# A decoder layer on one core: self values of four heads side by side, a final sum on two engines, a new order of the first batch

## The diff under test

1. Self values: the order of heads is made such that four heads in a row lie in four different groups of 32 rows; the values of four heads are issued together, at slots 3, 5, 7 and 9, ahead of the scores of that slot.
2. Combine: of each round's four tiles, two are summed on TensorE in PSUM (identity times the shared part, then four diagonal matrices of gates times the gathered rows), two on VectorE. The 32 diagonals are built on VectorE between the steps of the experts, in the weights' space of cross attention. The final scaling goes from VectorE to ScalarE.
3. First batch: input and the weights of the lines are loaded first and by themselves; the norms of the first batch are taken with a square root on ScalarE and a reciprocal on VectorE in place of GpSimd's power; the signed masks are made on ScalarE in place of VectorE; the keys of cross attention of batch 0 (which wait for the last of twelve weight loads) move into the first pass, after slots 2 and 4.

```diff
-HEAD = [8 * a + 4 * b + 2 * c + d for a in range(2) for b in range(2) for d in range(2) for c in range(2)]
+PAIR = [4 * a + 2 * b + d for a in range(2) for d in range(2) for b in range(2)]
+HEAD = [4 * (q // 2) + 2 * f + q % 2 for q in PAIR for f in range(2)]
...
-        return ([("gl", 0), ("proj", 0), ("proj", 1), ("take_gl", 0), ("lines", 0), ("lines", 1), ("lines", 2), ("norms", 0),
-                 ("take_proj", 0), ("take_proj", 1), ("vproj", 0)] + [("keys", c) for c in range(2)] +
-                [("take_v", 0), ("outer", 0), ("outer", 1), ("stage", 0), ("moment", 0), ("take_moment", 0),
-                 ("moment", 1), ("take_moment", 1)])
+        return [("gl", 0), ("vproj", 0), ("take_gl", 0), ("lines", 0), ("lines", 1), ("lines", 2), ("norms", 0), ("prep", 0),
+                ("take_v", 0), ("proj", 0), ("outer", 0), ("outer", 1), ("stage", 0), ("take_proj", 0), ("moment", 0),
+                ("take_moment", 0), ("proj", 1), ("take_proj", 1), ("moment", 1), ("take_moment", 1), ("prep", 1)]
...
+        if not cross_part:
+            steps += {2: [("keys", 0)], 4: [("keys", 1)]}.get(n, [])
...
+            sp.dma_start(xp[:, :, 1:T + 1], xT[0, :, :].rearrange("(k p) t -> p k t", p=P)).then_inc(xt_loaded, 16)
+            sp.dma_start(wall_s[:, :, 768:1024], wall[:, 768:1024].rearrange("(k p) n -> p k n", p=P)).then_inc(lines_in, 16)
...
-            pe.wait_ge(loaded, 16 * 3)
-            pe.wait_ge(prepared, 5)
+            pe.wait_ge(lines_in, 16)
+            pe.wait_ge(setup, 1)
...
-                    for m in (n, n + 1):
+                    for m in range(n, n + 4):
                         (vec_took if m % 2 else act_took)("pt", m)
...
-                        for m in (n, n + 1):
+                        for m in range(n, n + 4):
                             h = HEAD[m]
                             rows = slice(h % 8 // 2 * 32, h % 8 // 2 * 32 + 32)
                             mm = pe.matmul(o[rows, cols], v[:, j, h, :], pt[:, m % RING, src],
                                            start=(j == 0 and h % 2 == 0), stop=(j == 1 and h % 2 == 1))
...
+                        if n >= 3 and n % 2:
+                            values(2 * n - 6)
                         if n < PAIRS:
                             scores(n)
...
-                        if n >= 2:
-                            values(2 * n - 4)
...
+            for n in range(DT):
+                t = pe_tile(n)
+                pe.wait_ge(gathered[t % (2 * NC)], 16 * (t // (2 * NC)) + 16)
+                pe.matmul(bank[n][:, 0:D], ident, base_flat[:, t * D:(t + 1) * D], start=True, stop=False)
+                for i in range(K):
+                    mm = pe.matmul(bank[n][:, 0:D], diag[n * K + i], gr[t % (2 * NC)][:, i, :],
+                                   start=False, stop=(i == K - 1))
+                mm.then_inc(summed, 1)
...
+                    if name == "norms" and u.s is None:
+                        act.wait_ge(lines_asked, 1)
+                        nc.scalar.activation(rn[:, :], ss[:, :], ACT.Sqrt).then_inc(lines_done, 1)
+                    elif name == "prep" and n == 0:
+                        act.wait_ge(loaded, 16 * 3)
+                        act.wait_ge(setup, 3)
+                        for h in range(H):
+                            ins = nc.scalar.activation(mask_s[:, h, :], mask, ACT.Identity, scale=sgn[:, h:h + 1])
+                        ins.then_inc(masks_ready, 1)
...
+            def apply3(r):
+                act.wait_ge(scale_ready, r + 1)
+                for s in range(NC):
+                    ...
+                    src = acc[:, r % 2, s, :] if s < 2 else bank[2 * r + s - 2][:, 0:D]
+                    nc.scalar.activation(yo[:, r % 2, s, :], src, ACT.Identity, bias=nm3[:, t:t + 1],
+                                         scale=rv3[:, t:t + 1]).then_inc(yo_ready, 1)
+
+            for t in range(2 * NC):
+                load_rows_of(t)
+            for r in range(ROUNDS):
+                for t in range(NC * (r + 2), min(NC * (r + 3), N // P)):
+                    load_rows_of(t)
+                apply3(r)
...
+                    n = e0 + s
+                    c = pe_tile(n // K) * K + n % K
+                    nc.vector.tensor_scalar(diag[n], ident, gates_flat[:, c:c + 1], None, ALU.mult).then_inc(diag_ready, 1)
...
-                for k in range(K):
-                    for s in range(NC):
+                for i in range(K):
+                    for s in range(2):
```

More of the change, by code:

```diff
@@ L138, in plan @@
                 d.append(("pt", 2 * n - 1))
-            if n == 2:
+            if n == 3:
                 o += [("o", 0), ("o", 1)]
@@ L340, in build, with pe_tile @@
         NC = 4
-        ROUNDS, COMBINE_STEPS = N // P // NC, NC * (K + 2)
+        ROUNDS, COMBINE_STEPS = N // P // NC, 2 * K + 2 * NC
+        DT = 2 * ROUNDS
+        flat_w = [w[:, :, :].rearrange("p k n -> p (k n)") for w in (wq_s, wo_s)]
+        diag = [flat_w[n // 16][:, n % 16 * P:(n % 16 + 1) * P] for n in range(DT * K)]
+        def pe_tile(n):
+            return n // 2 * NC + 2 + n % 2
         gr = [w.rearrange("p (s c n) -> p s c n", c=K, n=D)[:, s, :, :] for w, n in (
@@ L347, in build @@
                               sb("rv3", [P, N // P]))
+        nm3 = sb("nm3", [P, N // P])
+        base_flat = base_all[:, :, :, :].rearrange("p b j n -> p (b j n)")
+        gates_flat = gates_all[:, :, :].rearrange("p b c -> p (b c)")
         loaded, loaded2, zeroed = sem("loaded"), sem("loaded2"), sem("zeroed")
         prepared, prepared2, pooled = sem("prepared"), sem("prepared2"), sem("pooled")
-        setup = sem("setup")
+        setup, lines_in, masks_ready = sem("setup"), sem("lines_in"), sem("masks_ready")
         xt_loaded, xr_loaded, ctx_loaded = sem("xt_loaded"), sem("xr_loaded"), sem("ctx_loaded")
@@ L381, in build @@
         var_ready, rstd_ready = sem("var_ready"), sem("rstd_ready")
+        diag_ready, summed, scale_ready = sem("diag_ready"), sem("summed"), sem("scale_ready")
         yo_ready, fin_step = sem("yo_ready"), sem("fin_step")
@@ L403, in _ @@
         def _(sp):
+            sp.dma_start(xp[:, :, 1:T + 1], xT[0, :, :].rearrange("(k p) t -> p k t", p=P)).then_inc(xt_loaded, 16)
+            sp.dma_start(wall_s[:, :, 768:1024], wall[:, 768:1024].rearrange("(k p) n -> p k n", p=P)).then_inc(lines_in, 16)
             sp.dma_start(cst[:, :], const).then_inc(loaded, 16)
             sp.dma_start(bias_s[:, :], bias).then_inc(loaded, 16)
-            sp.dma_start(wall_s[:, :, :], wall.rearrange("(k p) n -> p k n", p=P)).then_inc(loaded, 16)
-            sp.dma_start(xp[:, :, 1:T + 1], xT[0, :, :].rearrange("(k p) t -> p k t", p=P)).then_inc(xt_loaded, 16)
+            sp.dma_start(wall_s[:, :, 0:768], wall[:, 0:768].rearrange("(k p) n -> p k n", p=P)).then_inc(loaded, 16)
             for f in range(2):
@@ L536, in proj @@
                 def proj(j):
+                    if u.s is None and j == 0:
+                        pe.wait_ge(prepared, 4)
                     o = d_free("g1", j)
@@ L541, in proj @@
                     mm.then_inc(d_ready, 1)
+                    if u.s is None and j == TT - 1:
+                        pe.drain().then_inc(xt_used, 1)
                 def vals_proj():
+                    if u.s is None:
+                        pe.wait_ge(loaded, 16 * 3)
                     o = d_free("vproj")
@@ L549, in vals_proj @@
                     mm.then_inc(d_ready, 1)
-                    pe.drain().then_inc(xt_used, 1)
+                    if u.s is not None:
+                        pe.drain().then_inc(xt_used, 1)
                 def moment(j):
@@ L574, in scores @@
                 def scores(p):
-                    act_took("t", 0, p // 2)
-                    vec_took("t", 1, p // 2)
+                    if u.x is None and p == 0:
+                        pe.wait_ge(prepared, 5)
+                        pe.wait_ge(masks_ready, 1)
+                    act_took("t", 0, PAIR[p] // 2)
+                    vec_took("t", 1, PAIR[p] // 2)
                     ox = d_free("x", 2 * p), d_free("x", 2 * p + 1)
@@ L584, in scores @@
                             r = slice(32 * f, 32 * f + DH)
-                            pe.matmul(ox[f][:, cols], st_q[r, p, j * P:(j + 1) * P], keys_turned[r, p, 0:(j + 1) * P],
+                            pe.matmul(ox[f][:, cols], st_q[r, PAIR[p], j * P:(j + 1) * P], keys_turned[r, PAIR[p], 0:(j + 1) * P],
                                       start=(j == 0), stop=False)
@@ L588, in scores @@
                             r = slice(64 + 32 * f, 64 + 32 * f + 6)
-                            mm = pe.matmul(oy[f][:, cols], st_q[r, p, j * P:(j + 1) * P], keys_turned[r, p, 0:(j + 1) * P],
+                            mm = pe.matmul(oy[f][:, cols], st_q[r, PAIR[p], j * P:(j + 1) * P], keys_turned[r, PAIR[p], 0:(j + 1) * P],
                                            start=True, stop=True)
@@ L619, in values @@
```

(102 more changed lines are left out.)

## What the kernel has to compute

```python
x = layernorm(x + self_attention(x))        # 8 batches, T=256, D=256, 16 heads of 16
x = layernorm(x + cross_attention(x, ctx))  # 16 heads of 64, 256 context rows of 192
x = layernorm(x + experts(x))               # 32 experts, top 4 of each row, and a shared one

# self attention, per batch and head
write = exterior(x_prev @ W1w.T, x @ W2w.T)          # L / max(norm(L), 1e-12)
read  = exterior(x @ W1r.T, x @ W2r.T)
Jw = write @ J6
M  = cumsum(Jw[..., :, None] * Jw[..., None, :], time)
bias = abs((read @ M) @ Jw.T) * bias_scale           # 6 wide
attn = softmax(causal(q @ k.T / 4 + bias))
out  = (attn @ v) @ Wout.T + bout

# experts, last step, per row t
y[t] = shared[t] + sum(gate[t, k] * expert_out[e(t, k), slot(t, k)] for k in range(4))
```

## Where the time went without the edit

| what | value |
|---|---|
| time, median of 3 | 1039.63 us (1039.47 to 1039.64) |
| profiled execution: its own time, its span | 1042.0 us, 1040.1 us |
| busy over the span: PE, DVE, ACT, POOL | 898.2, 660.7, 446.7, 308.4 us |
| chain that ended last, by engine | PE 65%, DVE 13%, POOL 7%, issue 6%, DMA 4% |
| first PE instruction of any kind / first transpose of staged heads (L569) | 15.8 us / 42.78 us |
| 26 to 50 us: PE busy, granted clock, DMA share | 17.5 of 24, 0.93, 1.02 |
| 50 to 63 us: PE busy, granted clock, DMA share | 11.4 of 13, 0.64, 1.02 |
| 150 to 155 us (self slots): PE, DVE, ACT busy | 5.00, 3.16, 3.25 of 5 |
| 985 to 1010 us (combine): PE busy, granted clock, DMA share | 0, 0.50, 0.70 |
| gathers of the combine, issue to landing, median | 6.5 us |
| last variance of the combine ready on DVE | 1032.2 us |

### One profiled run, no edit

How to read it: one execution, slowest core, us unless ns; L and a number is a source line. 1 busy time by engine, 2 the same in 40 slices (tenths; PEclk the granted TensorE clock), 3 DMA queues, 4 the chain that set the end, 5 groups by cost and what they waited for, 6 DMA issues and landing times.

```text
span 1040.1 us, 18514 instructions
## 1 busy us (share of the span) xinstructions
PE 898.2 (86%) x6447; PEld 642.1 (62%) x6447; DVE 660.7 (64%) x2131; ACT 446.7 (43%) x1477; POOL 308.4 (30%) x298
## 2 busy tenths in 40 slices
PE   3798999999999999999999999999989977999600
PEld 2656676667567666766676667666656666788500
DVE  5565877587758766776776687758463744233277
ACT  0373565356445734662566256535643511223200
POOL 1440004330441226040504240432005014577701
PEclk9989999999999999999999999999899989999855
DMA  9960000100020001000100110010001044789273
GB/s 271 402 263 21 16 2 1 56 22 2 1 77 1 2 22 56 2 2 21 57 2 1 38 40 2 2 51 17 1 1 41 1 133 113 249 285 297 100 291 113
DMA packets 51384, 79.93 MB, mean 77 GB/s; under 512 B 7696, under 2 KB 40016, under 8 KB 51296
## 3 DMA queue, kind: packets, MB, share of 16 engines
q1 hardware_dynamic: 40800, 53.55, 16.0%
q0 software_dynamic: 8192, 16.82, 4.5%
q10 hardware_dynamic: 2304, 8.39, 2.2%
HBM read 43.05 MB, written 35.72 MB: 76 GB/s over the span
## 4 chain that ended last, share of the span: by engine, by line
PE 65%; DVE 13%; POOL 7%; issue 6%; DMA 4%; SPq 2%; ACT 2%; ACTq 0%; POOLq 0%; DVEq 0%
PE bank L700 7%; PE bank L755 6%; PE bank L686 6%; PE bank L744 5%; POOL by_token L1119 5%; PE bank L585 5%; PE bank L652 5%; PE bank L663 4%; PE bank L715 4%; PE bank L603 4%; PE bank L618 4%; PE bank L539 3%; PE bank L569 2%; DVE nm L1352 2%; DMA by_token<-kt,hp 2%
## 5 line engine op out<-in xcount | busy, mean ns | idle before, releaser
L959 ACT ACTIVATE prpt<-bank,nm 128x256 f32<-128x256 f32 x256 | 117.7, 472 | 106.0 <-DVE nm L1352 106.0
L950 ACT ACTIVATE prpt<-abnl,nm 128x128 f32<-128x128 f32 (+1 forms) x256 | 113.3, 444 | 21.6 <-DVE nm L1297 21.6
L1352 DVE TENSOR_REDUCE nm<-bank 128x2 f32<-128x512 f32 x128 | 82.2, 684 | 56.7 <-PE bank L700 56.7
L1078 POOL TENSOR_TENSOR rv<-va,powers 128x2 f32<-128x2 f32 x8 | 5.8, 721 | 330.9 <-DVE va L1328 330.9
L1066 POOL TENSOR_TENSOR rn<-ss,powers 128x64 f32<-128x64 f32 x8 | 84.4, 10544 | 46.8 <-DVE ss L1257 46.8
L1297 DVE CUSTOM_DVE_ANT_0 abnl<-abnl,bank,nsgn 128x128 f32<-128x128 f32 (+1 forms) x256 | 91.6, 411 | 0.9 <-issue 0.7
L1508 DVE COPY prpt<-bank 128x512 f32<-128x512 f32 x128 | 81.8, 680 | 0.0
L970 ACT ACTIVATE abnl<-bank 128x384 f32<-128x384 f32 x128 | 55.8, 488 | 57.7 <-PE bank L589 56.8
L700 PE MATMUL bank<-kt,abnl 64*128 64x256 f32 x512 | 72.6, 401 | 2.3 <-issue 1.9
L715 PE MATMUL bank<-cst,prpt 128*128 128x128 f32 x512 | 71.7, 280 | 0.9
L715 PEld LDWEIGHTS bank<-cst,prpt 128*128 128x128 f32 x512 | 54.7, 141 | 24.5 <-ACT prpt L959 16.5
(11 more groups left out here) (204 smaller groups left out, 1831.9 us busy)
## 6 DMA issues: line engine op xcount, KB each, us to landing
slots<-zero SPq DMA_DIRECT2D x16, 512.0 KB, 6.4
by_token<-zero SPq DMA_DIRECT2D x16, 512.0 KB, 6.5
prpt<-wgu SPq DMA_DIRECT2D x32, 256.0 KB, 3.1
stage<-wdn SPq DMA_DIRECT2D x32, 128.0 KB, 3.5
abnl<-slots SPq DMA_DIRECT2D x16, 256.0 KB, 3.6
wall_s<-slots SPq DMA_DIRECT2D x16, 256.0 KB, 4.5
prpt<-by_token ACTq DMA_DIRECT2D x8, 512.0 KB, 5.3
ct<-ctxT SPq DMA_DIRECT2D x16, 192.0 KB
```

The lines of the kernel that those rows point to most:

```text
L950: ins = nc.scalar.activation(pr[:, h % RING, cols], nl[:, h % RING, cols], ACT.Exp, bias=nm[:, h % RING, j:j + 1], scale=-1.0, accum_out=r ...
L959: ins = nc.scalar.activation(pr[:, h % RING, j * T:(j + 1) * T], o[:, j * T:(j + 1) * T], ACT.Exp, bias=nm2[:, h % RING, j:j + 1], scale=1 ...
L1352: nc.vector.tensor_reduce(nm2[:, h % RING, :], bank[u.a_bank("s", h)][:, :].rearrange("p (j t) -> p j t", j=TT), X, ALU.max, negate=True). ...
```

## A guess before measuring

TensorE was taken to bound the self slots, VectorE the combine rounds, and waits for weights, keys and power the first batch. Savings of 19 + 8 + 10 = 37 us, less 1, gave 1039.6 - 36 = 1004 us, between 993 and 1017.

## On the chip

Run time went down by 2.5%.

The changed kernel takes 1013.64 us, median of four runs (1012.89 to 1015.9), against 1039.64 before: the ratio is 0.975, with a 95% interval of 0.9731 to 0.9769. It is 26 us faster. The profiled execution took 1015.9 us, with a span of 1014.1.

What follows compares the result with a forecast made beforehand.

Steps and rivals of the forecast that it cites:

- the step that failed: Self slots: values of four heads at once save 0.67 us per four heads, 21 us in 32 places, less 2.
- the term of 2 us for waits: Self slots: 2 us taken off the 21 for waits on copies of the last two heads.
- The clock, counted in the combine alone: Combine: TensorE comes in at half its clock, one of the reasons to count 10 us of 17.
- both terms: First batch: head transposes near 27 us, 16 us earlier; keys, 4.53 and about 3 us, come back inside the first pass.
- The net: First batch: earlier transposes less the keys moved into the first pass, net 8 us.
- its term: Combine: a round takes 5 us in place of 9.4, 17 us over four, of which 10 us are counted.
- The diagonals on VectorE: Diagonals for the combine: 1 us taken off the 37 us of savings.
- The strongest way to end slower: Four column groups no faster than two, copies stall TensorE, combine and first batch return nothing: 1045 us; slower: chance 0.03.

## Review

### Why the prediction was right, and where its sum was wrong

The kernel was forecast at 1004 us, between 993 and 1017, and took 1013.6: faster as forecast and inside the range, but with 26 us won in place of 36.

**The main cause of the 26 us.** No part makes it alone; three share it. In the stages the largest net gain is the combine: with half of the sums on TensorE and the scaling on ScalarE, a round takes 5.0 to 5.6 us on VectorE in place of 9.4, and the stage 39.4 us in place of 53.2. With the combine put back alone the kernel took 1025.1 us, 11.4 more, and its rounds were 9.4 us again. Six middle batches won 10.4 us by the values; with these put back alone the kernel took 1021.3 us, 7.7 more. The first batch reaches its first transposes of heads 17.1 us earlier, and put back alone it costs 13.2 us (1026.8). That sums to 32.3 us. Of the 6.3 above 26, the first pass accounts for 3.6, since the new first batch and the new values both go with a longer one, and less together than one by one: 7.5 us with the old values, 7.6 us with the old first batch, 11.5 us with both new. The rest is not resolved: stages with the same code differed by up to 5.3 us between executions.

**Self values: the step that failed.** The prediction let four groups of columns save 0.67 us per four heads, 21 us in 32 places, and took off 2 for waits. The first half held: four heads take 0.79 us where two took 0.77, so 0.75 us are saved each time. The Trainium skill, page "TensorEngine Tiling (Array Packing)", section "Tiling Modes", lists four tiles of 32 columns for 128 rows, which operate independently; the trace agrees, with twice the heads in the same time. What failed is the term of 2 us for waits, argued from "work stands between the slots in most places". The values had also been cover: they stood between a slot's transposes and the next work that needs a bank from VectorE. Put ahead of the scores, they left TensorE waiting in a middle batch twice 0.54 us before a projection, 0.63 before the turn of x2 and 0.42 for a copied head, 2.1 us in all, against 0.17 us of such waits before the change. Six batches won 10.4 us in place of the 18 that 24 places of 0.75 us make. With the values moved behind the scores and nothing else changed, three of these waits were gone, six batches won 18.6 us, and the kernel took 1003.3 us. That is near the 1004 forecast, but of a kernel with another order than the one forecast. VectorE's own speed was not the limit, though it was what TensorE waited for: with the same work on VectorE the other order won 8.2 us more. It was the order of the work.

**The clock, counted in the combine alone.** In the first pass, where nothing of an earlier batch runs beside the slots, TensorE's granted clock was at half, 1.2 GHz, from 37 to 47, 54 to 58 and 75 to 78 us, 17 us in all (before, 10 us, from 54 to 64), and the pass lost more than its keys. With the old values put back it was at half for 7 us, from 40 to 47. Six useless matmuls, four of them placed into waits of this pass, kept the clock full through it, took 6.6 us off it, and brought the kernel to 1007.5 us. The stage from the last batch's heads to the experts took 2.6 us more with less work in it, but not because the change must cost there: in three other runs with the same code and the same 3.0 us of waits for VectorE's maxima it took 152.2, 150.5 and 148.4 us, at a mean clock of 0.91, 0.92 and 0.94 in place of 0.90. The last of these executions had the clock of the kernel before, 0.94, and was 2.7 us shorter than its 151.1, which is what four places of 0.67 us were forecast to bring. What decides how long the clock stays down in that stage is open.

**First batch: both terms near, their rest not.** The transposes of heads were forecast near 27 us and came at 25.7. They were 17.1 us earlier, but with the first batch put back the old code reached them at 40.2 us, not at 42.8, so that 2.6 of it lie between two executions of the same old code. The keys were to cost 4.53 and about 3 us inside the first pass; with the old values the pass took 7.5 more. The net was forecast at 8 us and came to 5.7, as the pass took 4.0 more with the new values (102.5 against 98.5). A theory formed afterwards, that the keys stood badly behind slot 2, fell: behind slots 7 and 8 they left TensorE at half clock from 37 to 60 us, the first pass took 105.0 us, and the kernel 1015.9.

**Combine: near its term, and above it by luck.** Of 17 us that VectorE would save, 10 were forecast to be left by a TensorE that starts at half clock and by late gathers. The stage won 13.8. TensorE's first tile took 2.83 us for its four weighted products and the next 1.89, so full clock was back at once, and after the first gather only that of the last round was waited for, 2.70 us. In the run with the six useless matmuls the stage took 39.9 us, but in four others with this combine 42.7 to 43.2: its first variance came 1.5 to 2.1 us later behind the last scatter, and its last round took 7.2 to 7.6 us in place of 5.6. So its worth lies from 10 to 14 us, and the 3.8 us above the forecast, which made up for part of what the values lacked, are luck of the execution. The diagonals on VectorE were taken as 1 us; the experts took 1.2 more, and 0.7 less when the diagonals were left out, but other runs with diagonals differ by 1.7.

**A rival whose price doesn't add up.** The strongest way to end slower was priced at 1045 us. Its own terms, nothing won and 1 us of stall in 32 places, give 1039.6 + 32 = 1072 us. It did not happen: four groups took 0.79 us where two took 0.77, and the combine and the first batch both won.

### What to carry to other kernels

A step in an in-order engine's list has a second use: it covers the wait of what stands behind it. Before moving or shortening one, look up what the next step waits for and how long ago that was asked for; here a saving of 3 us a batch brought 1.7 until the step stood where its cover was wanted. Where handshakes set the pace, read the granted clock of the stretch too: a wait on TensorE may be paid a second time in the clock of the work behind it. And before a stage's difference is put down to an edit, look at that stage in the runs that did not edit it: here 2.6 us of loss lay inside a spread of 5.3.

### What the runs showed of the hardware

TensorE's clock fell behind short waits. In the changed kernel it was busy 7.02 of 9 us from 28 to 37, with no wait above 1.74 us, and from 37 to 47 its granted clock was 0.51. With one matmul more in that stretch, from 35.9 to 36.9 us, and one behind it at 39.1, it was busy 8.25 of the same 9 us, and the clock stayed at 1.00 there and in the 10 us that follow. At half clock TensorE looks well used, since its instructions take twice as long (20.11 us busy of 23 in the run with later keys): the busy share doesn't show such a stretch, the clock column does.

The last round of the combine varies with it. In the run with the values behind the scores TensorE waited 2.78 us for a gather, and its first tile's products then took 3.41 us, at a clock of 0.55 from 987 to 990 us; the last variance came 7.2 us behind the third in place of 5.6. In the changed kernel the wait was 2.70 us, and the clock stayed up.
